# A two-layer graph transformer step: opening dealt anew among the engines, tiles 2 to 4 normalised by GpSimd, network layers signalled by halves, products of ones in waits

### What does this kernel compute?

```python
# N = 1250 nodes (10 tiles of 128 rows, the last of 98), D = 512, E = 21250 edges
h  = layernorm(x)
q, k, v = split(h @ w_qkv);  q, k = elu(q) + 1, elu(k) + 1        # linear attention, 8 heads
mix = (q @ (k.T @ v)) / (q @ sum(k)) @ w_out + b_out
deg = segment_sum(ew, dst)
gnn = segment_sum((h @ W)[src] * rsqrt(deg)[src] * ew * rsqrt(deg)[dst], dst) + b
x1  = x + mix + gnn                                               # then a narrow network of
h   = x1 through 7 layers of width 160 (2 positions), relu        # 7 layers on a few columns
# layer 2: layernorm, softmax attention (q over features, softmax(elu(k)+1) over nodes),
# low-rank graph product, then a Haar / gelu feed-forward with interpolation, added to x
```

### What was edited?

The window keys are counted from one instead of zero. In the opening, the variance of tile 1 is taken before the key weights' low parts, its square root by ScalarE instead of GpSimd's power; tiles 2 to 4 get their coefficients from GpSimd alone and tiles 5 to 9 from VectorE. GpSimd takes over most of the edges' arithmetic, VectorE the low parts of the value and node weights. TensorE runs products of a matrix of ones before its first transpose, behind it, and in two later places; the value product of tile 0 comes before the transposes of the edges. In the network every layer gives one signal for its main half and one for its rest, and buffers alternate by layer. The maxima of the second layer's keys are read from PSUM without ScalarE's copy, one early query goes to another bank, and gelu's doubling comes after the sums.

```diff
@@ opening, ScalarE
+            clear(ZERO_ACT[1])
             act.wait_ge(S["ln_ok"], 1)
             normalise(0)
             split_k(0)
+            ln_sqrt(2, 1, 2)
...
+            clear(ZERO_ACT[2])
+            k_out(1)
+            act.wait_ge(S["ln_pow0"], 1 + after["ln_pow0"])
+            normalise(2)
...
-            k_hi(0)
-            v_hi(0)
-            act.wait_ge(S["ln_ok"], 3)
-            normalise(2)
             split_hi(WQ)
-            k_out(1)
@@ opening, GpSimd
-            root(2, 1, 2)
-            for c in range(KC):
-                pool.wait_ge(S["wv_hi"], c + 1 + after["wv_hi"])
-                pool.tensor_tensor(wsl[:, WV, 1, c], wraw[:, WV, 1, c], wsl[:, WV, 0, c].bitcast(F32), ALU.subtract).then_inc(S["wv_lo"], 1)
+            pool.wait_ge(S["wk_lo"], 2)
             pool.memset(AT[:, ZERO_POOL[1][0]], 0.0).then_inc(S["at_zero"], 1)
+            pool.wait_ge(S["wv_lo"], KC)
+            pool.wait_ge(S["ld_edge"], 16 * 9)
+            st(pool.tensor_copy(frow[:, 2], erow[:, 1]))
+            st(pool.tensor_copy(frow[:, 3], erow[:, 2].bitcast(F32)))
+            pool.wait_ge(S["edges_ok"], 1)
+            st(pool.tensor_copy(frow[:, 1], frow[:, 1].bitcast(I32)))
+            st(pool.tensor_scalar(frow[:, 1], frow[:, 1], float(WIN), 1.0, ALU.mult, ALU.add))
+            pool.tensor_copy(frow[:, 0], frow[:, 0].bitcast(I32)).then_inc(S["edges_ok"], 1)
+            pool.wait_ge(S["three_var"], 1 + after["three_var"])
+            x, r, y = small[:, 3, 2:5], rstd[:, 2:5], small[:, 2, 2:5]
+            st(pool.tensor_tensor(r, x, lomask[:, 0:1].broadcast_to([P, 3]), ALU.pow))
...
+            pool.tensor_scalar(nmr[:, 2:5], y, -1.0, None, ALU.mult).then_inc(S["ln_pow0"], 1)
+            pool.memset(AT[:, ZERO_POOL[1][1]], 0.0).then_inc(S["at_zero"], 1)
+            dl, wf, vd = (edge[:, n, :] for n in range(3))
+            pool.wait_ge(S["edges_ok"], 3)
+            st(pool.tensor_copy(whl[:, :, 0], wf))
+            st(pool.tensor_tensor(whl[:, :, 1], wf, whl[:, :, 0].bitcast(F32), ALU.subtract))
+            pool.wait_ge(S["edges_ok"], 5)
+            st(pool.tensor_scalar(vd, dl, 0.0, float(WIN - 1), ALU.max, ALU.min))
+            st(pool.tensor_tensor(vd, vd, dl, ALU.subtract))
+            st(pool.tensor_scalar(vd, vd, 0.0, None, ALU.is_equal))
+            st(pool.tensor_tensor(dl, dl, rest[:, 1, :], ALU.add))
+            pool.tensor_tensor(key[:], dl, vd, ALU.mult).then_inc(S["keys_ok"], 1)
+            root(3, 5, T)
             split_lo(WQ)
-            split_lo(WH)
@@ opening, VectorE
             v.wait_ge(S["ld_xs"], 16)
             step(stats(1, 2))
             aggregate_stats(1, 2)
             ln_variance(1, 2)
+            wk_lo(0)
+            wk_lo(1)
+            xt_lo(0)
+            ln_roots(2, 1, 2, small[:, 2, 1:2])
+            wk_lo(2)
+            wk_lo(3)
...
-            step(v.tensor_scalar(vd, dl, 0.0, None, ALU.is_ge))
-            step(v.scalar_tensor_tensor(vd, dl, float(WIN), vd, ALU.is_lt, ALU.mult))
-            step(v.scalar_tensor_tensor(dl, dl, 1.0, rest[:, 1, :], ALU.add, ALU.add))
-            step(v.tensor_tensor(dl, dl, vd, ALU.mult))
-            v.tensor_scalar(key[:], dl, -1.0, None, ALU.add).then_inc(S["e_dve"], 1)
...
+            wh_lo(0)
+            wh_lo(1)
             k_elu(2)
             xt_lo(3)
+            wh_lo(2)
+            wh_lo(3)
             k_lo(2)
             v_lo(2)
+            v.wait_ge(S["keys_ok"], 1)
             count_outside()
@@ TensorE
+            def keep_busy(n, bank=pKV[0]):
+                for _ in range(n):
+                    pe.matmul(bank[:, 0:2 * P], onesf[:], onesf[:].rearrange("p (a n) -> p a n", a=1).broadcast_to([P, 2, P]), start=True, stop=True)
+            keep_busy(6)
             pe.wait_ge(S["consts"], 6)
...
             transposes(0)
+            keep_busy(2)
             k_product(0)
             transposes(1)
-            pe.wait_ge(S["c_dve"], 1)
+            v_product(0)
+            k_product(1)
+            pe.wait_ge(S["edges_ok"], 2)
             for k in range(4):                       # the transposes of the edges
...
-            v_product(0)
-            k_product(1)
             v_product(1)
+            transposes(2)
             kv(0)
-            transposes(2)
...
             def q_transposes(t):
+                if t == 1:
+                    pe.wait_ge(S["qt_lo"], 1)
+                    keep_busy(2, pT)
...
             pe.wait_ge(S["nq_sub"], T + after["nq_sub"])
+            keep_busy(3, pH)
@@ the network: TensorE, ScalarE, VectorE
-                        ins = pe.matmul(o, fw_rest(l)[0:FX, w], h[0:FX, 2, :], start=False, stop=True)
-                ins.then_inc(S["f_mm"], 1)
+                        pe.matmul(o, fw_rest(l)[0:FX, w], h[0:FX, 2, :], start=False, stop=True).then_inc(S["f_mm"], 1)
...
-                act.wait_ge(S["f_mm"], k + 1)
+                act.wait_ge(S["f_mm"], 2 * k + (1 if c >= EARLY else 2))
-                act.activation(hidden(c)[:, 0, :], m_[:, :], ACT.Relu).then_inc(S["f_hi"], 1)
+                act.activation(hidden(c, l)[:, 0, :], m_[:, :], ACT.Relu).then_inc(S["f_hi"], 1)
+                act.wait_ge(S["f_mm"], 2 * k + 2)
...
-                v.wait_ge(S["f_hi"], 2 * k + 2)
+                v.wait_ge(S["f_hi"], 2 * k + 1)
@@ maxima of the keys, layer 2
-            act.wait_ge(S["cmb_ps"], 1 + after["cmb_ps"])
-            act.activation(kmaxb[:], pH[:, :], ACT.Copy).then_inc(S["cmb_ok"], 1)
...
-                v.tensor_tensor(kept(t), kept(t), kmaxb[:], ALU.subtract).then_inc(S["z_sub"], 1)
+                v.tensor_tensor(kept(t), kept(t), pKV[0][:, :], ALU.subtract).then_inc(S["z_sub"], 1)
@@ a query's bank, gelu
-            b = (pQ, pH, pK)[n % 3] if n < len(order) - 6 else (pQ, pH)[n % 2]
+            b = (pQ, pH, pK)[n % 3] if n < len(order) - 5 else (pQ, pH)[n % 2]
...
-                    doubled(0)
                 if t == 8:
                     sums_hi(1)
+                    doubled(0)
```

More of the change, by code:

```diff
@@ L49 @@
 SLOTS = 4
-ZERO_POOL, ZERO_DVE, ZERO_ACT = ((0, 1), (5, 6, 7)), (2, 3, 4), (8, 9)
+ZERO_POOL, ZERO_DVE, ZERO_ACT = ((0, 1), (5, 6)), (2, 3, 4), (7, 8, 9)
 RSLOTS = 4
@@ L299, in fstep, with hidden @@
             return EARLY * l + c if c < EARLY else 6 * EARLY + (FC - EARLY) * l + c - EARLY
-        def hidden(c):
-            return Hd[:, c] if c < 2 else Hc[:, 2] if c == 2 else Hc[:, c - EARLY]
+        def hidden(c, l):
+            if c < EARLY:
+                return Hd[:, c] if c < 2 else Hc[:, 2]
+            return (Hd, Hc)[l % 2][:, c - EARLY]
         def kept(t):
@@ L324, in build @@
         for n in ("ld_edge", "ld_x", "ld_x2", "ld_w0", "ld_w1", "ld_w2", "ld_w3", "ld_wo",
-                  "c_pool", "c_dve", "w_hi", "w_lo", "wk_hi", "wk_lo", "wv_lo", "ld_xb", "e_dve", "e_pe", "sd",
+                  "c_pool", "edges_ok", "w_hi", "w_lo", "wk_hi", "wk_lo", "wv_lo", "ld_xb", "keys_ok", "e_pe", "sd",
                   "at_zero", "e_act", "ld_xc", "consts", "pad_zero",
@@ L349, in build @@
                 ("nu_hi", "h_out", T), ("q1_hi", "w_hi", 2), ("u1_hi", "wo_hi", 0), ("zt_hi", "kvt_hi", 1),
-                ("cmb_ok", "ksb_ok", 1), ("z_one", "oh_src", CP), ("zc_ps", "ksb_ps", 2), ("mw_hi", "m_hi", 4), ("kt_hi", "g_hi", T), ("a2_hi", "ats_hi", T),
+                ("z_one", "oh_src", CP), ("zc_ps", "ksb_ps", 2), ("mw_hi", "m_hi", 4), ("kt_hi", "g_hi", T), ("a2_hi", "ats_hi", T),
                 ("r2_hi", "qt_hi", T), ("g2_hi", "fw_hi", FFL), ("vt_hi", "ft_ok", 3), ("n_ps", "xt_ps", T),
@@ L424, in _ @@
             sp.dma_start(wraw[:, WH, 1], wview(w4[WH])).then_inc(S["ld_w3"], 16)
-            sp.wait_ge(S["e_dve"], 1)
+            sp.wait_ge(S["keys_ok"], 1)
             sp.wait_ge(S["rest_ok"], 1)
@@ L577, in onehots_upto @@
                     if g == 0:
-                        act.wait_ge(S["e_dve"], 1)
+                        act.wait_ge(S["keys_ok"], 1)
                     slot_free(act, g)
@@ L598, in _ @@
             split_k(3)
-            act.wait_ge(S["table_set"], 1 + after["table_set"])
-            act.activation(outside[:], onesf[:, 0:1], ACT.Exp).then_inc(S["table_set"], 1)
             split_v(0)
@@ L606, in _ @@
             split_v(3)
+            act.wait_ge(S["table_set"], 1 + after["table_set"])
+            act.activation(outside[:], onesf[:, 0:1], ACT.Exp).then_inc(S["table_set"], 1)
             xt_hi(1)
             k_out(0)
-            clear(ZERO_ACT[1])
+            v_hi(0)
+            k_hi(0)
+            clear(ZERO_ACT[2])
+            k_out(1)
+            act.wait_ge(S["ln_pow0"], 1 + after["ln_pow0"])
+            normalise(2)
             act.wait_ge(S["e_pe"], 1)
@@ L638, in _ @@
                 if t + 2 < T:
+                    if t == LAG:
+                        act.wait_ge(S["ln_ok"], 3)
                     normalise(t + 2)
@@ L877, in _ @@
             a2_hi(3)
+            first_exp(T - 2)
             first_exp(T - 1)
@@ L990, in _ @@
```

(140 more changed lines are left out.)

13 lines of the change are left out of this document (3 added, 10 removed).

### Where does the old version spend its time?

How to read it: one execution, slowest core, us unless ns; L and a number is a source line. 1 busy time by engine, 2 the same in 40 slices (tenths; PEclk the granted TensorE clock), 3 DMA queues, 4 the chain that set the end, 5 groups by cost and what they waited for, 6 DMA issues and landing times.

```text
span 587.8 us, 8713 instructions
## 1 busy us (share of the span) xinstructions
PE 551.5 (94%) x2921; PEld 451.3 (77%) x2921; DVE 466.7 (79%) x1049; ACT 320.8 (55%) x615; POOL 283.7 (48%) x317
## 2 busy tenths in 40 slices
PE   3888999999989999999999999999998999999997
PEld 2666888888878787888886766778876788788887
DVE  7978899989968688676998778668758786668985
ACT  6467889877855462213124765546455886423252
POOL 4664777777767414553843791002303673041562
PEclk9799999999989999999999999999999999999989
DMA  9400000000002021013004020000002000030004
GB/s 317 160 2 1 2 1 2 2 1 1 2 0 74 1 71 33 21 37 84 18 15 152 2 71 1 0 1 2 0 2 89 2 0 2 2 89 2 1 18 158
DMA packets 15079, 21.12 MB, mean 36 GB/s; under 512 B 3293, under 2 KB 6033, under 8 KB 15035
## 3 DMA queue, kind: packets, MB, share of 16 engines
q1 hardware_dynamic: 13674, 17.94, 9.6%
q10 hardware_dynamic: 1360, 2.62, 1.3%
HBM read 18.00 MB, written 2.56 MB: 35 GB/s over the span
## 4 chain that ended last, share of the span: by engine, by line
PE 66%; DVE 19%; issue 5%; ACT 5%; POOL 4%; DVEq 0%; POOLq 0%; ACTq 0%
PE p L2237 8%; PE p L2072 5%; PE pH L2088 5%; PE pQ L2088 4%; PE pQ L2357 4%; PE p L2357 4%; PE p L2088 4%; POOL qx L1209 2%; PE pH L2249 2%; DVE p L1512 2%; PE p L2322 2%; PE pH L2555 2%; PE pQ L2249 2%; PE pQ L2555 2%; POOL xT L1197 2%
## 5 line engine op out<-in xcount | busy, mean ns | idle before, releaser
L1028 POOL TENSOR_TENSOR Loh<-onehot,whl 128x512 fp32r<-128x512 bf16 x85 | 89.4, 1052 | 40.9 <-DVE onehot L1412 40.9
L2237 PE MATMUL p<-G,ATs 128*128 128x512 f32 x300 | 70.5, 391 | 0.0
L2237 PEld LDWEIGHTS p<-G,ATs 128*128 128x128 f32 x300 | 55.9, 188 | 11.6 <-issue 0.2
L2072 PEld LDWEIGHTS p<-Roh,Loh 128*128 128x128 f32 x340 | 50.5, 192 | 14.1 <-issue 6.6
L1412 DVE TENSOR_SCALAR onehot<-iota_src,srclo 128x128 bf16<-128x128 bf16 x170 | 57.5, 378 | 0.7 <-DVE flagint L1424 0.7
L2072 PE MATMUL p<-Roh,Loh 128*128 128x200 f32 x340 | 51.4, 274 | 2.8 <-DVE AT L1443 2.3
L2088 PE MATMUL pQ<-wsl,xT 128*128 128x512 f32 x168 | 49.2, 424 | 4.7 <-DVE xT L1316 2.6
L2088 PE MATMUL pH<-wsl,xT 128*128 128x512 f32 x168 | 47.8, 414 | 1.0 <-DVE xT L1316 1.0
L580 ACT ACTIVATE away<-iota_key,key 128x200 f32<-128x200 f32 x85 | 38.6, 454 | 13.6 <-PE p L2072 13.5
L1443 DVE TENSOR_TENSOR AT<-AT,p 128x200 f32 x85 | 30.1, 355 | 14.0 <-PE p L2072 12.5
L582 ACT ACTIVATE Roh<-away,onesf 128x200 fp32r<-128x200 f32 x85 | 39.4, 463 | 2.8
(11 more groups left out here) (659 smaller groups left out, 1445.7 us busy)
## 6 DMA issues: line engine op xcount, KB each, us to landing
xb<-in_x SPq DMA_DIRECT2D x9, 256.0 KB, 2.6
out<-nodes SPq DMA_DIRECT2D x9, 256.0 KB
raw<-in_L_mix_w_qkv SPq DMA_DIRECT2D x2, 1024.0 KB, 5.0
wraw<-in_L_mix_w_qkv ACTq DMA_DIRECT2D x2, 512.0 KB, 4.7
wraw<-in_L_mix_w_qkv ACTq DMA_DIRECT2D x1, 1024.0 KB, 8.7
nodes<-in_x SPq DMA_DIRECT2D x1, 1024.0 KB, 9.8
wraw<-in_L_mix_w_qkv SPq DMA_DIRECT2D x1, 1024.0 KB, 12.0
wraw<-in_L_gnn_W SPq DMA_DIRECT2D x1, 1024.0 KB, 14.2
```

The lines of the kernel that those rows point to most:

```text
L1028: pool.tensor_tensor(Loh[:, g % SLOTS], o, w, ALU.mult).then_inc(S["oh_pool"], 1)
L2072: ins = pe.matmul(pW[g % 2][:, 0:T * WIN], Loh[:, g % SLOTS, c, part, :], roh(g, c), start=(c + part == 0), stop=(c + part == 2))
L2237: ins = pe.matmul(pG[u][:, :], ATs[:, u, x, s_, :], G[:, y, s_, :], start=(s_ + n == 0), stop=(s_ == T - 1 and n == 2))
```

### What were the times without the change?

| | before |
|---|---|
| median of three runs | 589.72 us |
| profiled execution, its own time | 589.59 us |
| its span | 587.8 us |
| TensorE busy | 551.5 us (94%) |
| VectorE busy | 466.7 us (79%) |
| ScalarE busy | 320.8 us (55%) |
| GpSimd busy | 283.7 us (48%) |
| granted TensorE clock, mean | 0.988 |
| chain that ended last | TensorE 66%, VectorE 19%, ScalarE 5%, GpSimd 4%, issue 5% |

### What happened to the run time?

New time over old: 0.9924, so faster.

| | before | after |
|---|---|---|
| median | 587.98 us (5 runs, 587.36 to 590.27) | 583.02 us (5 runs, 582.62 to 585.04) |
| profiled execution, its own time | 589.59 us | 583.02 us |
| its span | 587.8 us | 581.3 us |
| TensorE / VectorE / ScalarE / GpSimd busy | 551.5 / 466.7 / 320.8 / 283.7 us | 551.8 / 452.1 / 321.4 / 278.6 us |
| granted clock, mean | 0.988 | 0.996 |

The ratio is 0.9924 (95% interval 0.9906 to 0.9942): 4.5 us less, 5.0 by the medians. The spans differ by 6.5 us, since the profiled execution of before was one of its longer ones. Two runs of the whole record lie far outside all others, one of the kernel before at 902.71 us and one of the kernel with the bank alone at 1371.83 us, and are left out of the ratios and ranges.

What follows compares the result with a forecast made beforehand. TensorE was taken to bound the kernel from 80 us on, its clock and tile 1's coefficient chain to hold the opening. 589.7 - 5.5 (opening) - 1.4 (small terms behind) = 582.8 us, between 576.5 and 588.5.

Steps and rivals of the forecast that it cites:

- With products of ones around the first transposes the first key and value products go to near 3 us each.: Opening, TensorE's clock: first key and value products, 5.30 and 5.49 us, run near 3 us, 2.3 and 2.5 less.
- The second value product ends some 4 us sooner, the keys are done near 35 us.: Opening: tile 1's coefficients come some 3 us earlier; keys move from VectorE, done at 43 us, to GpSimd, near 35.
- The first one-hot then waits for TensorE alone and comes 6 us sooner, 5.5 of which reach the end.: End of opening: first one-hot, at 49.63 us, comes 6 us sooner; 5.5 counted, as VectorE takes over eight weight parts.
- its other side: Opening: GpSimd's chains and memory traffic delay tile 2 and keys; loop starts 2 to 3 us late, 592.5 us; slower 0.06.
- What the opening saves reaches the end nearly whole, since no work is taken from TensorE later.: Whole kernel: time saved ahead of the adjacency's groups reaches the end nearly whole, as TensorE bounds from 80 us on.
- The other places bring nothing.: Behind the opening: every changed place other than the network layers and the key sums was put at nothing.
- Network 0.8, key sums 0.6.: Behind the opening: about 0.8 of 1.6 us of network layers' waits for VectorE, 0.6 of 2.3 us before key sums.

Runs made afterwards that it cites:

- the bank alone: The kernel before with only tile 6's query product moved to the third bank and its wait: 586.72 us against 587.51 (0.9987); second look 586.81 against 588.05 (0.9975).
- the new opening and the bank alone: The changed kernel with all its edits behind the adjacency's loop taken back: 586.17 us against 588.61 for the kernel before, ratio 0.9954.
- bank and later edits, no late ones, old opening: The kernel before with the bank and all edits behind the loop except the two later places of ones: 583.14 us against 588.05, ratio 0.9917.

### Why the forecast of the time was right and its reasons mostly not

The cause of the outcome: about 5 us (4.5 by the ratio of 0.9924) come from waits of TensorE behind the opening and the half clock granted after some of them. These were taken away or shortened by the other bank at the end of the adjacency's loop together with the edits to the network, the maxima and gelu. With these edits and the old opening the kernel took 583.6 us against 588.6 before (0.9907), without the late products of ones 583.1 against 588.1 (0.9917); the whole change took 583.0. With tile 6's query product alone put back in its old bank the time was 587.3, as before (1.0000). The new opening adds nothing to this that these runs resolve.

The forecast was 582.8 us, 6.9 below 589.7, of which 5.5 in the opening and 1.4 behind it. Measured between the medians of five runs each it was 5.0 (587.98 to 583.02). Step by step:

- *With products of ones around the first transposes the first key and value products go to near 3 us each.* The times are right: 5.30 to 3.42 and 5.49 to 2.99 us. The reason holds for the first alone. Without those ones the key product takes 5.49 us, but the value product 2.99 us all the same: it now stands ahead of the edges' small transposes, and the 1.55 us for which TensorE idled ahead of both are gone; which of the two matters, no run shows. The whole kernel then takes 584.0 us and not 583.0, and the intervals overlap. The forecast took the clock from the stretch of 20 to 30 us, which has the value product: 0.50 from 20 to 25 us. Beside the key product, at 10.78 us, the granted clock of the same profile reads 1.00, so that half the clock is told there by its pace alone.
- The Trainium skill's page "TensorE: Matmul & The Clock Gate", section "Wait — 56ns, not 53.3ns?", gives start-to-start times of 426.7 and 215.7 ns for 512 columns at the two levels. This case's traces come near: less the last matmul's own 0.63 and 0.39 us, twelve in 5.49 and in 2.88 us are 442 and 226 ns a step.
- *The second value product ends some 4 us sooner, the keys are done near 35 us.* Right and better: 25.9 for 31.4 us, and 31.9 us.
- *The first one-hot then waits for TensorE alone and comes 6 us sooner, 5.5 of which reach the end.* This is the step that failed. It came 2.05 us sooner. VectorE had the coefficients of tiles 5 to 9 to compute ahead of the input of tile 3, and their power is made by GpSimd behind the keys. VectorE waited 3.48 us and then took 4.8 us for four operations on five numbers each, beside GpSimd's low parts of the query weights (4.97 us). TensorE idled 5.37 us and then worked at half the clock (4.54 us for twelve matmuls). With these coefficients moved behind the count of outside edges the one-hot came at 42.26 us, 7.4 sooner than before, and the kernel took 577.4 us, 5.6 less than the change by the medians and 4.6 by the ratios. The forecast named such a delay as its other side ("GpSimd's chains of dependent small operations and its memory traffic beside VectorE") and priced it wrongly: it took the gain of the opening, and did not make a loss.
- On that slowness the Trainium skill's page "SBUF — State Buffer", section "Who interferes with whom", says that a VectorE instruction with two SBUF inputs contends with a GpSimd instruction that reads SBUF. The trace agrees: 1.25 us beside GpSimd's subtraction, 0.15 us once it had ended. The third of the four, a tensor_scalar with one tensor input, was as slow (1.19 us); the same section has that operation contend in the modes that use both ports. Whether it ran in one, no run here shows.
- *What the opening saves reaches the end nearly whole, since no work is taken from TensorE later.* Wrong too. By the profiles the aggregation takes back 2.3 us up to tile 8's mix. One part is a wait for the network weights on GpSimd's queue, 1.24 us, and 1.1 to 1.2 us in every profile with the new opening and in none with the old one; another 1.1 us comes and goes in kernels of either kind, so it isn't the opening's.
- *The other places bring nothing.* Wrong, and this made up for the opening. The other bank of one query product, a term put at nothing, takes away 2.04 us of waiting and the half clock behind it; the loop from first one-hot to the sum of the degrees fell from 131.0 to 127.0 us. In all eleven profiles it is 127.0 to 128.3 us with the new bank, and 131.0 or 132.1 with the old.
- *Network 0.8, key sums 0.6.* By the timelines the network gave 1.0, the stretch from the key sums to the context products 1.2 and the stage behind them 1.2, and 0.6 were lost ahead of the key sums. The stage behind the context products is where gelu's order lies, which the forecast priced at nothing, a miss of 1.2 us. There a wait of 1.3 us became 0.3, and half the clock was granted behind the long one in four of five profiles of the old order. In the fifth, with the new opening and the bank alone, the wait was 1.32 us but the clock stayed full, and the stage took 83.7 us, as short as with the new order (83.9 to 84.0) and not 85.1 to 86.6 as in the other four. So by this one profile it is the clock behind the wait that costs the time there, and not the wait.

The forecast hit the time by luck: the opening's 5.5 us, which did not come, and the bank's and gelu's terms, which were not foreseen, are of a size. It forecast 6.9 us less and 5.0 came; the other 1.7 us lie in the kernel before, which measured 587.98 us beside the changed one and not 589.7.

Open is why the parts don't add up. The bank alone gave 0.8 and 1.2 us in two looks, yet 4.3 us where all the rest was in place, while every profile shows some 4 us won in the loop. The granted clocks of the timed runs bear on it: with the bank alone they were 0.988 and 0.987 on the mean, against 0.991 and 0.989 for the kernel before beside it. Its runs at 0.991 took 585.3 and 585.8 us on the mean in the two looks, those at 0.984 took 587.1 and 587.4. So the clock, spared behind the bank's wait, was lost elsewhere as often or more. Where, one profile per kernel doesn't show; the wait ahead of gelu's sums is one place. That this accounts for the whole difference is argued and not shown. Open too is whether the opening brings a little: with the bank it took 586.2 us (0.9954), the bank alone 586.7 and 586.8 (0.9987 and 0.9975), and the intervals overlap.

### What carries over to other kernels?

Look for waits of one to two microseconds on a busy TensorE, and ask which bank, buffer or order of two operations makes them: here the bank of one product (4.3 us less with all the rest in place) was needed for the gain, and the large new opening was not. When work moves to another engine, follow what queues behind it: here the small operations for tiles 5 to 9 had to stand behind the input of tile 3 for the new opening to pay (577.4 us and not 583.0). Read the granted clock of the timed runs beside their times: a clock spared at one wait can be lost at the next. And read the lead at several landmarks, as a lead at one point is often returned at the next.

### What did the runs show of the hardware?

- VectorE operations on five numbers a partition took 1.18 to 1.25 us beside a GpSimd subtraction of 512 columns, and 0.15 to 0.17 us after it: each took about as long as one of GpSimd's four parts (4.97 us in all).
- After TensorE's waits of 2.04 us (loop's end, old bank) and 5.37 us (opening) its clock was granted at 0.50, and matmuls took twice the time; after the wait of 1.3 us before gelu's sums this happened in four of five profiles. With waits of 0.3 us there, in six profiles of the new order, it did not.
- The length of a wait alone does not decide it: a wait of 1.89 us ahead of the key sums (bank and later edits, no late ones, old opening) and one of 1.35 us at 223 us of the kernel before left the clock at 1.00.
- The first twelve 512-column matmuls of the kernel before took 5.30 us, and 5.49 in the changed kernel without the early ones, while the granted clock of both profiles read 1.00: at the start of a span the pace says more than that row.
